# W_o of the last image moved ahead of the preceding FFN, the last steps in free PSUM banks and in token halves

**Profiler page.** One profiled execution on the slowest core, in us unless ns is written; L12 is line 12 of the kernel. 1 busy time (PEld: TensorE's weight loads), 2 busy tenths in 40 slices (PEclk: granted clock), 3 DMA queues, 4 the chain that ended last, 5 costly groups with the idle time before them and its releaser, 6 DMA issues.

```text
span 435.1 us, 9881 instructions
## 1 busy us (share of the span) xinstructions
PE 368.5 (85%) x3545; PEld 261.5 (60%) x3588; DVE 288.9 (66%) x539; ACT 238.9 (55%) x408; POOL 172.0 (40%) x367
## 2 busy tenths in 40 slices
PE   0335686999999999999999999999999989796764
PEld 0122364666676767676767676767676757574442
DVE  2224176886868687868686868686878776775520
ACT  2123425666767676767676767676757563534301
POOL 7032022545554546454545454545434323212200
PEclk9998669799999999999999999999999989898975
DMA  5966797959596878787878787675753534200000
GB/s 173 226 157 149 181 257 203 269 171 257 174 245 187 230 209 220 208 223 202 219 202 223 202 224 201 199 210 160 203 151 102 145 108 132 88 27 1 26 24 24
DMA packets 72266, 74.13 MB, mean 170 GB/s; under 512 B 6387, under 2 KB 66075, under 8 KB 72219
## 3 DMA queue, kind: packets, MB, share of 16 engines
q1 hardware_dynamic: 71355, 73.11, 61.5%
q10 hardware_dynamic: 864, 0.39, 0.3%
HBM read 51.98 MB, written 21.04 MB: 168 GB/s over the span
## 4 chain that ended last, share of the span: by engine, by line
PE 75%; DMA 7%; issue 5%; ACT 5%; DVE 4%; SPq 1%; POOL 1%; ACTq 0%; POOLq 0%
PE bank L910 14%; PE bank L1034 8%; PE bank L971 7%; PE bank L921 7%; PE bank L998 6%; PE bank L947 4%; PE bank L937 4%; PE bank L903 4%; PE bank L956 3%; PE bank L973 3%; PE bank L1037 3%; PE bank L1000 3%; PE bank L1015 3%; PE bank L984 3%; DMA q_st<-top_rows 3%
## 5 line engine op out<-in xcount | busy, mean ns | idle before, releaser
L628 ACT ACTIVATE probs<-bank 128x1024 f32<-128x1024 f32 x64 | 65.2, 1018 | 50.9 <-PE bank L1000 50.2
L774 DVE TENSOR_REDUCE top<-bank 128x4 f32<-128x1024 f32 x64 | 78.0, 1219 | 19.6 <-PE bank L973 19.5
L784 DVE TENSOR_TENSOR bank<-bank,cap_kq 128x512 f32<-128x512 f32 x64 | 44.7, 698 | 23.0 <-PE bank L1015 21.6
L971 PE MATMUL bank<-k_st,q_st 96*128 96x256 bf16 x256 | 48.3, 283 | 2.8 <-DMA k_st<-qk_parts 2.8
L921 PE MATMUL bank<-rows,band 102*32 102x256 f32 x512 | 34.1, 411 | 17.4 <-DMA rows<-gray_padded 17.4
L998 PE MATMUL bank<-q_st,k_st 99*128 99x256 bf16 x256 | 47.3, 278 | 1.0 <-DMA q_st<-top_rows 0.8
L1034 PE MATMUL bank<-probs,v_ring 128*32 128x256 f32 x512 | 42.4, 403 | 3.9 <-DVE rest L761 1.9
L779 DVE TENSOR_REDUCE top<-bank 128x4 f32<-128x512 f32 x64 | 41.6, 649 | 0.0
L471 POOL TENSOR_SCALAR var<-mv 128x2 f32<-128x2 f32 x16 | 3.6, 227 | 95.2 <-DVE mv L816 95.2
L633 ACT ACTIVATE probs<-bank 128x512 f32<-128x512 f32 x64 | 38.0, 594 | 3.8 <-DVE bank L784 3.6
L791 DVE STREAM_TRANSPOSE u<-bank 128x256 f32<-128x256 f32 x64 | 28.7, 448 | 11.1 <-PE bank L1037 5.9
(11 more groups left out here) (97 smaller groups left out, 750.9 us busy)
## 6 DMA issues: line engine op xcount, KB each, us to landing
x_sb<-in_x SPq DMA_DIRECT2D x16, 768.0 KB, 6.0
rows<-gray_padded SPq DMA_DIRECT2D x48, 256.0 KB
qk_parts<-parts SPq DMA_DIRECT2D x48, 256.0 KB, 3.1
q_st<-qk_parts SPq DMA_DIRECT2D x96, 128.0 KB, 3.0
k_st<-qk_parts SPq DMA_DIRECT2D x96, 128.0 KB, 3.0
gray_padded<-gray SPq DMA_DIRECT2D x16, 258.0 KB, 3.1
out_dram<-z SPq DMA_DIRECT2D x16, 256.0 KB, 3.0
rows<-gray_padded SPq DMA_DIRECT2D x32, 24.0 KB
```

The source lines that it names most:

```text
L628: nc.scalar.activation(probs[:, g, :, 0:S], ps_k0, ACT.Exp, scale=SCALE).then_inc(exp0_done, 1)
L774: nc.vector.tensor_reduce(top[:, 1, g // 2, :, g % 2], ps_hi, AX.X, ALU.max, negate=True).then_inc(max_hi_done, 1)
L784: nc.vector.tensor_tensor(ps_k1, ps_k1, cap_kq[:, :].unsqueeze(1).to_broadcast([P, G, P]), ALU.min).then_inc(capped, 1)
L971: nc.tensor.matmul(ps_hi[:, i, :], q[:, hh, P:S], k[:, hh, :], start=(i == b * two), stop=False, skip_group_check=True)
```

**Old kernel.**

| what | value |
|---|---|
| time, median of 3 runs (lowest to highest) | 435.55 us (433.94 to 436.83) |
| the profiled execution: its own time, its span | 436.89 us, 435.1 us |
| PE, DVE, ACT, POOL busy in the span | 85%, 66%, 55%, 40% |
| granted TensorE clock, 405 to 410 us of the span | 1.00 |
| the same, 410 to 415 and 415 to 420 us | 0.75, 0.56 |
| the same, 420 to 425, 425 to 430, 430 to 435.1 us | 1.00, 0.62, 0.50 |
| PE busy, 410 to 435.1 us, in the same five stretches | 1.83, 4.04, 1.70, 3.16, 1.73 us |

**Reference program.**

```python
h = edge                                    # (|conv_x(gray)| + |conv_y(gray)|) / 2
# attention, 16 heads of width 16, causal, low-rank Q, K, V
y = h + softmax(mask(Q K^T / 4)) V @ W_o    # of layernorm(h)
out = y + layernorm(y) @ sign(weight).T     # the "FFN"
```

**Change tried.** In step 17 TensorE now issues `project(15)` ahead of `feed_forward(14)`. For images from 13 on the transposed layer norm is written to bank 0, and W_o and the FFN of image 15 write each token half to a bank of its own; VectorE adds and measures the halves of image 15 one by one, and each half of its result has its own store. VectorE does `add_y` of image 15 ahead of `add_z` of image 14, and `measure_y` of images 13 to 15 directly behind `add_y`. Thirteen products of constants, whose results nobody reads, are put into step 17: five ahead of `project(15)` and eight behind `feed_forward(14)`. `WHOLE` is not used.

```diff
 V_RING = 4
 ST_RING = 3
 ON_VECTOR = 2
+WHOLE = IMAGES - 3
 
 
 def live(n):
...
         ps_z = bank[:, 7, :].rearrange("p (t d) -> p t d", t=T)
         ps_y = bank[:, 7, :].rearrange("p (t d) -> p t d", t=T)
         ps_qk = [bank[:, 7 - i, :].rearrange("p (t s) -> p t s", t=T) for i in range(2)]
+        ps_y_last = (bank[:, 2, 0:D], bank[:, 1, 0:D])
+        ps_z_last = (bank[:, 7, 0:D], bank[:, 1, 0:D])
+        ps_yt_last = bank[:, 0, :].rearrange("p (c s) -> p c s", c=T)
         ps_w = bank[:, 7, :].rearrange("p (c o) -> p c o", c=T)
 
 
...
 
         at_done = sem("at_done")
         proj_done = sem("proj_done")
+        top_proj_done = sem("top_proj_done")
+        top_ffn_done = sem("top_ffn_done")
+        top_z_done = sem("top_z_done")
+        top_y_done = sem("top_y_done")
         y_done = sem("y_done")
         stats2_done = sem("stats2_done")
         mv2_done = sem("mv2_done")
...
                                      ).then_inc(st_in[n % ST_RING][hf], 16)
 
             def store_z(n):
+                if n == IMAGES - 1:
+                    for t in range(T):
+                        sp.wait_ge(z_done if t else top_z_done, n + 1 if t else 1)
+                        sp.dma_start(out[n, t * P:(t + 1) * P, :], z[:, n % 2, t, :]).then_inc(z_out[n % 2], 16)
+                    return
                 need(sp, z_done, n + 1)
                 sp.dma_start(out[n:n + 1].rearrange("a (t p) d -> p (a t) d", p=P),
                              z[:, n % 2, :, :]).then_inc(z_out[n % 2], 16)
...
                         store_z(i - 3)
                     if live(i + 4):
                         load_rows(i + 4)
-            for s in range(2):
-                sp.wait_ge(z_out[s], 16 * IMAGES // 2)
+            sp.wait_ge(z_out[0], 16 * IMAGES // 2)
+            sp.wait_ge(z_out[1], 16 * (IMAGES // 2 + 1))
 
 
         @block.gpsimd
...
             def copy_yt(n):
                 act.wait_ge(yt_done, n + 1)
                 need(act, ffn_done, n)
-                nc.scalar.copy(yn_t[:, :, :], ps_yt).then_inc(yt_copied, 1)
+                nc.scalar.copy(yn_t[:, :, :], ps_yt_last if n >= IMAGES - 3 else ps_yt).then_inc(yt_copied, 1)
 
             act.wait_ge(warmed, 1)
             nc.scalar.activation(first[:, :], first[:, :], ACT.Copy)
...
                                     attn[:, c, :, :, :].rearrange("p q x d -> p (q x d)")).then_inc(at_done, 1)
 
             def add_y(n):
+                if n == IMAGES - 1:
+                    dve.wait_ge(yn_done, T * (n - 1))
+                    for t in range(T):
+                        dve.wait_ge(proj_done if t else top_proj_done, n + 1 if t else 1)
+                        nc.vector.tensor_tensor(y[:, n % 2, t, :], ps_y_last[t], h_ring[:, n % H_RING, t, :],
+                                                ALU.add).then_inc(y_done if t else top_y_done, 1)
+                        dve.wait_ge(y_done if t else top_y_done, n + 1 if t else 1)
+                        nc.vector.bn_stats(stats2[:, t, :], y[:, n % 2, t, :]).then_inc(stats2_done, 1)
+                    return
                 dve.wait_ge(proj_done, n + 1)
                 need(dve, yn_done, T * (n - 1))
                 nc.vector.tensor_tensor(y[:, n % 2, :, :], ps_y, h_ring[:, n % H_RING, :, :],
...
 
             def measure_y(n):
                 dve.wait_ge(y_done, n + 1)
-                for t in range(T):
+                for t in range(T if n < IMAGES - 1 else 0):
                     nc.vector.bn_stats(stats2[:, t, :], y[:, n % 2, t, :]).then_inc(stats2_done, 1)
                 need(dve, shift2_done, n)
                 for t in range(T):
...
                     nc.vector.bn_aggr(mv2[:, t, :], stats2[:, t, :]).then_inc(mv2_done, 1)
 
             def add_z(n):
+                need(dve, z_out[n % 2], 16 * (n // 2))
+                if n == IMAGES - 1:
+                    for t in range(T):
+                        dve.wait_ge(ffn_done if t else top_ffn_done, n + 1 if t else 1)
+                        nc.vector.tensor_tensor(z[:, n % 2, t, :], ps_z_last[t], y[:, n % 2, t, :],
+                                                ALU.add).then_inc(z_done if t else top_z_done, 1)
+                    return
                 dve.wait_ge(ffn_done, n + 1)
-                need(dve, z_out[n % 2], 16 * (n // 2))
                 nc.vector.tensor_tensor(z[:, n % 2, :, :], ps_z, y[:, n % 2, :, :], ALU.add).then_inc(z_done, 1)
 
             nc.vector.memset(first[:, :], 0.0).then_inc(warmed, 1)
...
                 if i == 1:
                     copy_signs()
 
+                if i == LAST - 1:
+                    add_y(i - 2)
+                    measure_y(i - 2)
                 if live(i - 3):
                     add_z(i - 3)
                 if live(i - 1):
...
                 if live(i):
                     max_lo(i, 2)
 
-                if live(i - 2):
+                if live(i - 2) and i < LAST - 1:
                     add_y(i - 2)
+                    if i >= LAST - 3:
+                        measure_y(i - 2)
                 if live(i - 1):
                     cap(i - 1, 3)
                 if live(i - 1):
                     turn_values(i - 1, 2)
                 if live(i):
                     max_hi(i, 3)
-                if live(i - 2):
+                if live(i - 2) and i < LAST - 3:
                     measure_y(i - 2)
                 if live(i - 1):
                     turn_attn(i - 1, 0)
...
                                                    src[:, t, c * P:(c + 1) * P], ident[:, :])
                 last.then_inc(done, 1)
 
-            def product(dst, src_t, w, done):
+            def product(dst, src_t, w, done, top_done=None):
                 for t in range(T):
                     for c in range(T):
-                        last = nc.tensor.matmul(dst[:, t, :], src_t[:, c, t * P:(t + 1) * P], w[:, c, :],
+                        last = nc.tensor.matmul(dst[t], src_t[:, c, t * P:(t + 1) * P], w[:, c, :],
                                                 start=(c == 0), stop=(c == T - 1))
+                    if t == 0 and top_done:
+                        last.then_inc(top_done, 1)
                 last.then_inc(done, 1)
 
             def filters(n):
...
 
             def project(n):
                 pe.wait_ge(at_done, T * (n + 1))
+                if n == IMAGES - 1:
+                    pe.wait_ge(max_lo_done, NG * IMAGES)
+                    product(ps_y_last, a_t[:, n % 2, :, :], w_out, proj_done, top_proj_done)
+                    return
                 need(pe, z_done, upto(n - 1))
                 need(pe, v_copied, upto(n + 3))
-                product(ps_y, a_t[:, n % 2, :, :], w_out, proj_done)
+                product((ps_y[:, 0, :], ps_y[:, 1, :]), a_t[:, n % 2, :, :], w_out, proj_done)
 
             def turn_y(n):
                 pe.wait_ge(yn_done, T * (n + 1))
+                if n >= IMAGES - 3:
+                    pe.wait_ge(max_hi_done, NG * IMAGES)
+                    pe.wait_ge(yt_copied, n)
+                    turn(ps_yt_last, yn, yt_done)
+                    return
                 need(pe, o_turned, NG * upto(n + 1))
                 need(pe, rest_done, 2 * upto(n + 4))
                 turn(ps_yt, yn, yt_done)
...
             def feed_forward(n):
                 pe.wait_ge(yt_copied, n + 1)
                 need(pe, v_copied, upto(n + 4))
-                product(ps_z, yn_t, w_sign, ffn_done)
+                if n >= IMAGES - 2:
+                    pe.wait_ge(z_done, n)
+                if n == IMAGES - 1:
+                    pe.wait_ge(y_done, n + 1)
+                    product(ps_z_last, yn_t, w_sign, ffn_done, top_ffn_done)
+                    return
+                product((ps_z[:, 0, :], ps_z[:, 1, :]), yn_t, w_sign, ffn_done)
+
+            def keep_warm(count):
+
+                for _ in range(count):
+                    nc.tensor.matmul(bank[:, 5, :], ident_bf[:, :], mask_qk[:, :, :], start=True, stop=True)
 
             pe.wait_ge(drawn, 2 * TAPS + 5)
             pe.wait_ge(band_ready, 1)
...
                     pe.wait_ge(signed, 1)
                     pe.wait_ge(v_copied, 3)
                     turn(ps_w, signs, turned)
+                if i == LAST - 1:
+                    keep_warm(5)
+                    project(i - 2)
                 if live(i - 3):
                     feed_forward(i - 3)
+                if i == LAST - 1:
+                    keep_warm(8)
 
                 if live(i - 1):
                     key_scores_first(i - 1, 2)
...
                     turn_max(i, 0)
                 if i == 2:
                     pe.wait_ge(out_in, 16)
-                if live(i - 2):
+                if live(i - 2) and i < LAST - 1:
                     project(i - 2)
 
                 if live(i - 1):
```

**After the run.** The edit saved 3.0% of the run time.

The changed kernel takes 422.03 us (median of 4 runs, 419.26 to 423.64); the kernel before, timed beside it, 434.75 us (433.43 to 436.83). The ratio is 0.970, with a 95% interval of 0.962 to 0.977: 12.7 us less, between 9.9 and 16.5 us by the interval.

A forecast was written before the change was run, and what follows sets the result against it. No throughput binds: from about 392 us the kernel is a chain through all engines, with TensorE mostly waiting and granted the lower clock. Terms -1.7 - 3.3 - 0.5 - 2.3 - 0.3 = -8.1 us gave 427.5 us, range 424.5 to 431.0.

The forecast's parts named there:

- the five terms: The parts of the predicted gain: -1.7, -3.3, -0.5, -2.3 and -0.3 us, in sum -8.1 us.
- Image 13's statistics: VectorE measures them directly behind the addition; the GpSimd and ScalarE chain starts about 3 us earlier, counted as -1.7 us.
- the next wait, the cut of the last maxima on GpSimd, also ends only some 2 us earlier: Step at image 13 that limited the gain from its earlier statistics to -1.7 us.
- likewise, but pays it back: Image 14 gains like image 13, but the last group's capping and the attention's end slip behind its statistics; no net gain.
- W_o of image 15: Starts at 415.4 instead of 419.74 us, after attention and five constant products, taking 3.0 instead of 1.97 us: -3.3 us.
- Halved addition and statistics: Image 15's first addition and statistics run under W_o's second product: -0.5 us.
- Last transposes and FFN at the upper clock: With the layer norm's wait filled, transpose 0.66 instead of 1.11 us, FFN 1.97 instead of 3.78 us: -2.3 us.
- Last addition: Done in halves, it saves about half of its 0.69 us: -0.3 us; the store still lands last.
- The way to "not faster": Clock stays low: W_o and image 14's FFN take 3.8 us each, constant products delay the last transpose; about 435.5 us.

**Why the prediction was right in its direction and wrong in its size.**

The prediction was 427.5 us, -8.1 us, with a range of 424.5 to 431.0 us; measured were 422.03 us, -12.7 us. The direction held; two of the five terms were much too small.

**The main cause.** The gain has two halves. One is VectorE's order: measuring the layer norm's statistics of images 13 and 14 directly behind the addition. Put into the kernel before with nothing else, this took it to 429.35 us (ratio 0.984, interval 0.980 to 0.988); taken out of the changed kernel, it left 429.02 us (0.985, 0.979 to 0.990) of its 422.03 us (0.970). The other half is the end itself, image 15's W_o starting as soon as its attention is there, in free banks and halves, on a TensorE that stays at the upper clock in the trace. In the traces the first is 5.7 of 14.0 us, counted from the start of image 13's W_o, and the rest 8.4 us.

**Image 13's statistics: sized at -1.7 us, measured -4.29 us.** The step that failed was "the next wait, the cut of the last maxima on GpSimd, also ends only some 2 us earlier". The next transposes on TensorE wait for the cut and for an exponential on ScalarE, and the exponential came last. The kernel before shows it:

```profile
396.57 0.22 POOL L498 TENSOR_TENSOR top_parts<-top_rest,top_parts 128x16 bf16<-128x16 f32 x1
...
397.73 0.58 ACT L633 ACTIVATE probs<-bank 128x512 f32<-128x512 f32 x1
...
398.41 0.27 PE L1051 MATMUL bank<-ident_bf,top_parts 128*24 128x128 bf16 x2 [0.78 <-issue]
...
401.65 2.30 PE L910 MATMUL bank<-w_sign,yn_t 128*128 128x256 f32 x8
```

The cut ended at 396.79 us, the exponential at 398.31 us, and the transposes started at 398.41 us. With everything else changed and only the statistics put back, it was the same: cut to 396.39 us, exponential to 397.90 us, transposes from 398.01 us. The exponential stands in ScalarE's order behind image 13's normalization, so it moved by nearly as much as the statistics did: these transposes start 8.03 instead of 10.76 us behind W_o's start, 2.73 us earlier, while the cut ended only 1.27 us earlier. The other 1.56 us go with the clock, which the prediction left out of this term: from these transposes to image 13's FFN took 3.24 us before and 1.99 us after, and from that FFN to image 14's W_o 3.91 and 3.60 us. The FFN itself after the change:

```profile
395.31 1.99 PE L943 MATMUL bank<-w_sign,yn_t 128*128 128x256 f32 x8
```

Before, TensorE had waited 2.76 us ahead of image 13's transposes and the clock then fell (0.77 from 400 to 405 us); after, it stayed at 1.00. All five traces with early statistics have this FFN at 1.99 to 2.00 us, both with late ones at 2.30 and 2.52 us. Of the 4.29 us the statistics put into the kernel before with nothing else brought 3.81 us (17.91 to 14.10 us).

**Image 14, "likewise, but pays it back": half right.** The attention of image 15 did slip: from image 14's W_o to its last turned piece 7.66 us became 7.85 us. But image 14's transposes, which stand ahead of image 15's W_o on TensorE, came 1.30 us earlier (6.48 instead of 7.78 us), and the wait right ahead of them shrank from 2.62 to 0.62 us.

**W_o of image 15: sized at -3.3 us, measured -6.13 us at its start, with no loss in its length.** Its start was put at 415.4 us, 9.84 us behind image 14's W_o: the attention at 413.5 us and 1.9 us for the five constant products after it; 3.0 us were given for its length. Measured were 8.05 us, 0.2 us behind the attention, and 1.89 us. The step that failed was to put the five products behind the attention: image 14's transposes were done earlier, and the products ran, at the upper clock, while the attention was still being finished. They held W_o up by no more than 0.15 us. So the changes did not add up as separate terms: the earlier statistics freed TensorE sooner, and with the clock up W_o started as its attention was there. With the statistics late and all else changed, W_o started 3.07 us behind its attention, after transposes and constant products at the lower clock. The order itself, W_o ahead of the FFN, is worth 1.8 us at the upper clock, worked out from one trace with the order undone, and 3.9 us if the fall of the clock behind the longer wait that it left there (2.15 instead of 0.41 us) is counted with it; the times of that kernel, medians of 422.74 and 425.05 us, neither show nor exclude that.

**The rest held.** Halved addition and statistics, W_o's start to the last statistics: -0.5 us expected, -0.66 us measured. Last transposes and FFN at the upper clock: -2.3 and -2.24 us. Last addition: -0.3 and -0.27 us. The store's end behind the last addition came 0.44 us earlier, which the prediction had left out.

**The constant products** are a small part. Without them the kernel took 423.73 us (ratio 0.973, 0.968 to 0.978, against 0.970), and in the trace only the last FFN was slower, 3.51 instead of 1.99 us. Until then the clock stayed up without them: W_o and image 14's FFN took 1.99 and 1.89 us. The shorter waits are not shown to be the whole reason. In five traces with early statistics TensorE waited the same 1.33 and 0.62 us ahead of image 14's transposes; behind these it ran at the upper clock in three and at the lower one in two, among them the kernel before with early statistics alone (FFN 3.68 us). The Trainium skill, page "TensorE: Matmul & The Clock Gate", Part 1, knows two states of the clock, 1.2 and 2.4 GHz, by how busy TensorE has been. On the two levels the traces agree: the eight matmuls of a W_o or an FFN took 1.89 to 1.99 us at the one and 3.78 us at the other. The way to "not faster" that the prediction named, a clock at its lower level that makes the constant products a burden, didn't come in the change's trace; it was seen in part with W_o put back behind image 14's FFN, where each of the first products took 0.43 us.

**Left open:** how the second half divides over all executions between W_o's place, the free banks, the halves and the clock, and what decides the clock behind image 14's transposes. The traces show single executions, and the differences between the times, 0.970 to 0.973, lie within their intervals.

**What to carry to other kernels.**

Where the last images leave engines with little to do, the order in which an engine takes its instructions can be worth a change of its own, here half of the gain: a short operation that begins a chain through other engines belongs ahead of work that nobody waits for yet. When a wait is for several things, look at the end of each in the timeline, not only at the one that the profile names, before sizing what an earlier one brings. And where the clock can fall in a wait, gains aren't separate terms: at image 13 the shorter wait went with the upper clock in every trace, and the work behind it got shorter too. At image 14 it did so in three of five, so such a gain is not to be counted on.

**What the hardware showed that was not expected.**

- The same work behind the same waits ran at either clock. With W_o put back behind image 14's FFN, and in the kernel before with early statistics and constant products, TensorE waited 1.33 and 0.62 us at the same places ahead of image 14's transposes; then four constant products took 1.91 us in the one and 1.03 us in the other. The Trainium skill, page "TensorE: Matmul & The Clock Gate", Part 1, calls the point up to which matmuls run at the lower clock run-variable; in this pair it was the fall of the clock that varied.
- Constant products need not pay over all executions: the kernel before with early statistics and 24 of them took 425.4 to 431.0 us, without them 427.39 to 429.44 us. Whether the longer ones met the lower clock is not shown, as only the shortest was traced.
- The clock may fall a while after the wait: in the change without constant products, after 2.14 us without work, the last transposes took 0.65 us, as at the upper clock, and the FFN behind them 3.51 us.
- Image 13's W_o started anywhere from 385.29 to 387.65 us in kernels that are the same up to there, a spread as large as most single parts of this change.
